# Opening of a two-layer transformer kernel: weights in three transfers, modulation split in two, scaled rows moved to VectorE, maxima placed among the V halves, gates placed later

## The diff under test

The weights of layer 0 come in three transfers (q, k, v), each with its semaphore, and ScalarE and VectorE round and split each as it comes. Only the two modulation columns that layer 0's first `ht` reads are loaded and multiplied in front; the other six are loaded behind the weights, multiplied by TensorE in the new step `init 6` (into O, not the side unit), and evicted by ScalarE. The scaled rows of the first batch's layer norm (`lnb`, batch 0) are computed by VectorE and no longer by ScalarE. In the first batch two of the four maxima come between the two V halves, two behind them, and the gates and the residual (`xp`) follow the first score step.

```diff
--- before.py
+++ after.py
@@ -91,13 +91,10 @@
             if mixture[0][1][0] == "down":
                 steps.append(mixture.pop(0))
 
-    for s in (("load",), ("init", 0), ("ln", 0), ("lnb", 0), ("init", 1), ("ht", 0), ("scb",),
-              ("proj0", 0), ("v0", 0), ("v0", 1), ("gates",), ("xp",)):
+    for s in (("load",), ("init", 0), ("ln", 0), ("init", 1), ("lnb", 0), ("init", 5), ("ht", 0), ("scb",),
+              ("proj0", 0), ("v0", 0), ("init", 6), ("max0", 0, 0), ("max0", 0, 1), ("v0", 1),
+              ("max0", 0, 2), ("max0", 0, 3), ("proj0", 1), ("init", 2)):
         add(0, *s)
-    for i in range(4):
-        add(0, "max0", 0, i)
-    add(0, "proj0", 1)
-    add(0, "init", 2)
     add(0, "mt0", 0)
     for k in range(total):
         for p in range(PAIRS):
@@ -105,6 +102,9 @@
             prev = (k, p - 1) if p else (k - 1, PAIRS - 1)
             for jc in range(NC):
                 add(k, "sc0", p, jc)
+                if k == p == jc == 0:
+                    add(0, "gates")
+                    add(0, "xp")
                 if jc:
                     add(k, "sum0", p, jc)
                 elif prev[0] >= 0:
@@ -410,11 +410,12 @@
         Y = side[:, 0, :].rearrange("p (c d) -> p c d", c=NC)
 
 
-        s_wq = sem("loaded_w0")
+        s_wq = [sem(f"loaded_w0_{q}") for q in "qkv"]
         s_small = sem("loaded_small")
         s_w1 = sem("loaded_w1")
         s_c = sem("loaded_c")
         s_bo = sem("loaded_output_bias")
+        s_mod0 = sem("loaded_mod_columns0")
         s_mod = sem("loaded_mod")
         s_wgate = sem("loaded_gate_weights")
         s_whi = sem("weights_rounded")
@@ -630,10 +631,12 @@
             ov = out.rearrange("b (c p) d -> b p c d", p=P)
             sp.dma_start(craw, cT).then_inc(s_c, 16)
             sp.dma_start(xin[:, :, :], xv[0]).then_inc(x_in.sem, 16)
-            for l in range(2):
-                sp.dma_start(rawm.rearrange("p (l k) d -> p l k d", l=2)[:, :, 2 * l:2 * l + 2, :],
-                             wmod[:, :, 3 * l:3 * l + 2, :]).then_inc(s_mod, 16)
-            sp.dma_start(raw0, wqkv0).then_inc(s_wq, 16)
+            sp.dma_start(rawm[:, 0:2, :], wmod[:, 0, 0:2, :]).then_inc(s_mod0, 16)
+            for q, landed in zip(w0_parts, s_wq):
+                sp.dma_start(raw0[:, q], wqkv0[:, q]).then_inc(landed, 16)
+            sp.dma_start(rawm[:, 4:6, :], wmod[:, 1, 0:2, :]).then_inc(s_mod, 16)
+            sp.dma_start(rawm.rearrange("p (l k) d -> p l k d", l=2)[:, :, 2:4, :],
+                         wmod[:, :, 3:5, :]).then_inc(s_mod, 16)
             for k in range(2):
                 sp.dma_start(wgate[:, :, k, :], wmod[:, :, 2 + 3 * k, :]).then_inc(s_wgate, 16)
             sp.dma_start(bo[:, :], bout0.partition_broadcast(P)).then_inc(s_bo, 16)
@@ -815,17 +818,23 @@
                 if n == 0:
                     act.wait_ge(s_const, 1)
                     act.activation(onesr[:, :], ones[:, :], COPY).then_inc(s_ones0, 1)
-                if n == 1:
-                    act.wait_ge(s_wq, 16)
-                    for q in w0_parts:
-                        act.activation(w0[:, 0, q], raw0[:, q], COPY).then_inc(s_whi, 1)
+                for part in {1: (0, 1), 5: (2,)}.get(n, ()):
+                    act.wait_ge(s_wq[part], 16)
+                    q = w0_parts[part]
+                    act.activation(w0[:, 0, q], raw0[:, q], COPY).then_inc(s_whi, 1)
+                if n == 6:
+
+                    act.wait_ge(s_pm, 2)
+                    mp = O[:, 0:6 * B].rearrange("p (k b) -> p k b", k=6)
+                    act.activation(modc[:, 2::2, :], mp[:, 0::2, :], COPY).then_inc(s_modc, 1)
+                    act.activation(modc[:, 3::2, :], mp[:, 1::2, :], ID, bias=1.0).then_inc(s_modc, 1)
 
             def ht(ph, l):
 
                 t, u, col = ph.k, unit(ph, "ht", l), ph.col
                 act.wait_ge(ht_ps[l].sem, ht_ps[l].at(ph.path, t))
-                if t == l == 0:
-                    act.wait_ge(s_modc, 2)
+                if t == 0:
+                    act.wait_ge(s_modc, 2 + 2 * l)
                 b, c = modc[:, 2 * l, col:col + 1], modc[:, 2 * l + 1, col:col + 1]
                 if l != 1:
                     to = hT if l < 3 else fTs[1 - ph.first]
@@ -833,6 +842,8 @@
                 act.activation(h32[:, :], u[:, 0, :], ID, bias=b, scale=c).then_inc(h32_up[l].sem, 1)
 
             def lnb(ph, n):
+                if ph.k == n == 0:
+                    return
                 src = normed(ph, n)
                 act.wait_ge(rstd_up[n].sem, rstd_up[n].at(ph.path, ph.k))
                 for c in range(NC):
@@ -994,12 +1005,13 @@
                 if n == 1:
 
                     dve.wait_ge(s_pm, 1)
-                    mp = side[:, 0, 0:8 * B].rearrange("p (k b) -> p k b", k=8)
-                    dve.tensor_copy(modc[:, 0::2, :], mp[:, 0::2, :]).then_inc(s_modc, 1)
-                    dve.tensor_scalar(modc[:, 1::2, :], mp[:, 1::2, :], 1.0, None, ALU.add).then_inc(s_modc, 1)
-                    for done, q in enumerate(w0_parts, 1):
-                        dve.wait_ge(s_whi, done)
-                        dve.tensor_tensor(w0[:, 1, q], raw0[:, q], as32(w0[:, 0, q]), ALU.subtract).then_inc(s_w0, 1)
+                    mp = side[:, 0, 0:2 * B].rearrange("p (k b) -> p k b", k=2)
+                    dve.tensor_copy(modc[:, 0, :], mp[:, 0, :]).then_inc(s_modc, 1)
+                    dve.tensor_scalar(modc[:, 1, :], mp[:, 1, :], 1.0, None, ALU.add).then_inc(s_modc, 1)
+                for part in {1: (0,), 5: (1, 2)}.get(n, ()):
+                    q = w0_parts[part]
+                    dve.wait_ge(s_whi, part + 1)
+                    dve.tensor_tensor(w0[:, 1, q], raw0[:, q], as32(w0[:, 0, q]), ALU.subtract).then_inc(s_w0, 1)
                 if n == 3:
 
                     dve.wait_ge(s_w1, 16)
@@ -1047,6 +1059,16 @@
                 dve.wait_ge(A.sem, A.n)
                 dve.tensor_scalar(negmean[:, :], mv[:, :, 0], -1.0, None, ALU.mult)
                 dve.tensor_scalar(ve[:, :], mv[:, :, 1], EPS, None, ALU.add).then_inc(ve_up[n].sem, 1)
+
+            def lnb(ph, n):
+
+                if ph.k or n:
+                    return
+                dve.wait_ge(rstd_up[0].sem, rstd_up[0].at(ph.path, 0))
+                for c in range(NC):
+                    i = dve.tensor_scalar(nrm[:, c, :], xin[:, c, :], rstd[:, c:c + 1], shift[:, c:c + 1],
+                                          ALU.mult, ALU.add)
+                i.then_inc(nrm_up[0].sem, 1)
 
             def ht(ph, l):
 
@@ -1311,7 +1333,7 @@
                         dve.tensor_tensor(acc[:, half_out, :], acc[:, half_out, :], vt[:, half_out, :], ALU.add
                                           ).then_inc(fout_up.sem, 1)
 
-            run(dve, {"init": init, "gates": gates_step, "ln": ln, "gain1": gain1, "ht": ht, "proj0": proj0,
+            run(dve, {"init": init, "gates": gates_step, "ln": ln, "lnb": lnb, "gain1": gain1, "ht": ht, "proj0": proj0,
                     "max0": max0, "zt": zt_step, "rz0": rz0_step,
                       "out0": out0, "gate0": gate0, "count": count, "full": full, "pos": pos, "proj1": proj1,
                       "max1": max1, "nat": nat, "weights": lo_parts, "post1": post1, "route": route, "gu": gu, "down": down}, [dve_a])
@@ -1329,10 +1351,10 @@
 
 
             pe.wait_ge(s_silu, 2)
-            pe.wait_ge(s_mod, 32)
-            mp = side[:, 0, 0:8 * B].rearrange("p (k b) -> p k b", k=8)
-            for k in range(8):
-                i = mm(mp[:, k, :], rawm[:, k, :], sT[:, k // 4, :])
+            pe.wait_ge(s_mod0, 16)
+            mp = side[:, 0, 0:2 * B].rearrange("p (k b) -> p k b", k=2)
+            for k in range(2):
+                i = mm(mp[:, k, :], rawm[:, k, :], sT[:, 0, :])
             i.then_inc(s_pm, 1)
             pe.wait_ge(s_modc, 2)
             pe.wait_ge(s_gconst, 22)
@@ -1352,6 +1374,14 @@
                 mm(o, w_hi, m_hi, stop=False)
                 mm(o, w_lo, m_hi, start=False, stop=False)
                 return mm(o, w_hi, m_lo, start=False)
+
+            def init(ph, n):
+
+                if n == 6:
+                    pe.wait_ge(s_mod, 32)
+                    for k in range(6):
+                        i = mm(O[:, k * B:k * B + B], rawm[:, 2 + k, :], sT[:, (2 + k) // 4, :])
+                    i.then_inc(s_pm, 1)
 
             def gates_step(ph):
                 u = claim(ph, "gates")
@@ -1441,6 +1471,8 @@
                 pe.wait_ge(p0_up.sem, p0_up.at(ph.path, t, NC * p + jc))
                 if p == 0:
                     pe.wait_ge(v0_up.sem, v0_up.at(ph.path, t, jc // 2))
+                if t == p == jc == 0:
+                    pe.wait_ge(s_modc, 4)
                 if jc == 0:
                     pe.wait_ge(oc0_up.sem, oc0_up.at(ph.path, t, p - 1))
                 for h in range(2):
@@ -1631,7 +1663,7 @@
                            start=fc == 0 and c == 0, stop=fc == FC - 1 and c == NC - 1, skip_group_check=True)
```

(2 more changed lines are left out.)

## The computation

```python
mod = (_silu(L0_c) @ L0_wmod).reshape(L0_c.shape[0], 6, 1, -1)
sa, ca, ga, sb, cb, gb = (mod[:, i] for i in range(6))
ga = (2 * (ga >= 0) - 1) * jnp.maximum(jnp.abs(ga), 0.25)
...
h = _layernorm(x) * (1 + ca) + sa
q, k, v = h @ Wq, h @ Wk, h @ Wv            # 8 heads of 64
attn = softmax(q @ k.T * SCALE)
x = x + ga * ((attn @ v) @ Wout + bout)
...
```

## Where the time went without the edit

| | us |
|---|---|
| time, median of 3 runs | 594.3 (593.84 to 595.72) |
| profiled execution, time | 596.34 |
| its slowest core, span | 594.6 |
| spans of the eight cores | 588.8 to 594.6 |
| TensorE busy | 558.0 (94%) |
| VectorE busy | 375.1 (63%) |
| ScalarE busy | 337.0 (57%) |
| GpSimd busy | 268.9 (45%) |

### Its profile

How to read it: one execution, slowest core, us unless ns; L and a number is a source line. 1 busy time by engine, 2 the same in 40 slices (tenths; PEclk the granted TensorE clock), 3 DMA queues, 4 the chain that set the end, 5 groups by cost and what they waited for, 6 DMA issues and landing times.

```text
span 594.6 us, 8727 instructions; the slowest of 8 cores (588.8 to 594.6 us)
## 1 busy us (share of the span) xinstructions
PE 558.0 (94%) x3164; PEld 351.4 (59%) x3164; DVE 375.1 (63%) x683; ACT 337.0 (57%) x508; POOL 268.9 (45%) x224
## 2 busy tenths in 40 slices
PE   7899999999999999899988999999999989999994
PEld 6544455545554556444455445366767767888884
DVE  4557856785678555858676775875643376755554
ACT  4356664676466555445546556756566655555651
POOL 3146643664456445455222012405234445566663
PEclk9899999999999999889999899999999997999998
DMA  7207650000000000000000000000000000000000
GB/s 175 77 0 191 202 142 1 1 2 17 2 2 0 1 1 0 2 0 2 2 0 1 2 0 1 2 0 1 1 1 2 1 1 0 15 5 1 1 1 24
DMA packets 11169, 13.04 MB, mean 22 GB/s; under 512 B 1360, under 2 KB 8944, under 8 KB 11120
## 3 DMA queue, kind: packets, MB, share of 16 engines
q1 hardware_dynamic: 11120, 12.41, 7.8%
HBM read 11.86 MB, written 0.55 MB: 21 GB/s over the span
## 4 chain that ended last, share of the span: by engine, by line
PE 64%; DVE 18%; issue 8%; ACT 6%; POOL 2%; DMA 1%; SPq 0%; POOLq 0%; ACTq 0%; DVEq 0%
PE ring L1322 38%; PE O L1322 13%; PE Y L1322 9%; DVE nm L1195 3%; DVE nm L1068 3%; PE Y L1418 2%; DMA Pt<-wqkv 1%; ACT nrm L839 1%; DVE st L1040 1%; DVE th L1270 1%; ACT th L961 1%; DVE acc L1292 1%; POOL rstd L733 1%; PE ring L1592 1%; ACT Pt L930 1%
## 5 line engine op out<-in xcount | busy, mean ns | idle before, releaser
L799 POOL TENSOR_TENSOR hs<-hs,th 128x512 f32<-128x512 f32 x64 | 93.3, 1459 | 100.2 <-DVE th L1270 100.1
L1322 PE MATMUL O<-Pt,V 128*64 128x512 f32 (+1 forms) x512 | 105.2, 621 | 0.0
L867 ACT ACTIVATE Pt<-ring 128x1024 f32<-128x1024 f32 x64 | 65.4, 1022 | 60.5 <-PE ring L1322 59.1
L1322 PE MATMUL ring<-hT,w 128*128 128x512 f32 (+1 forms) x336 | 93.9, 415 | 2.3 <-DVE w L1002 1.0
L1270 DVE SCALAR_TENSOR_TENSOR th<-th,ring 128x512 f32<-128x512 f32 x64 | 44.0, 687 | 80.6 <-ACT th L961 80.4
L1068 DVE TENSOR_REDUCE nm<-ring 128x2 f32<-128x1024 f32 x64 | 75.2, 1220 | 28.4 <-PE ring L1322 28.2
L930 ACT ACTIVATE Pt<-ring 128x1024 f32<-128x1024 f32 x64 | 65.1, 1023 | 41.3 <-PE ring L1322 41.0
L1322 PE MATMUL ring<-qk 64*128 64x512 f32 x512 | 84.1, 438 | 4.4 <-DVE nm L1068 2.0
L1195 DVE TENSOR_REDUCE nm<-ring 128x2 f32<-128x1024 f32 x64 | 76.1, 1221 | 18.5 <-PE ring L1322 18.2
L747 POOL TENSOR_TENSOR PS<-PS,Pt 128x1024 f32<-128x1024 f32 x32 | 76.4, 2387 | 16.4 <-ACT Pt L867 15.7
L1322 PEld LDWEIGHTS ring<-qk 64*128 64x128 f32 x512 | 44.7, 190 | 51.7 <-issue 24.6
(11 more groups left out here) (191 smaller groups left out, 740.0 us busy)
## 6 DMA issues: line engine op xcount, KB each, us to landing
wgu<-wgu SPq DMA_DIRECT2D x8, 512.0 KB, 10.8
wd<-wd SPq DMA_DIRECT2D x8, 256.0 KB, 11.6
biasd<-tabx SPq DMA_DIRECT2D x1, 2048.0 KB, 12.6
xin<-x SPq DMA_DIRECT2D x4, 256.0 KB, 3.1
Pt<-wqkv SPq DMA_DIRECT2D x1, 768.0 KB, 8.2
Pt<-wmod SPq DMA_DIRECT2D x2, 256.0 KB, 4.9
out<-acc SPq DMA_DIRECT2D x4, 128.0 KB, 1.8
wgate<-wmod SPq DMA_DIRECT2D x2, 128.0 KB, 7.2
```

What stands on the lines that cost most here:

```text
L799: pool.tensor_tensor(hs[:, turn(ph, n), :], hs[:, turn(ph, n), :], th[:, n % 2, :], ALU.mult).then_inc(hs_up.sem, 1)
L867: act.activation(Pt[:, jc, :, :], unit(ph, "sc0", p, jc)[:, :, :], EXP, scale=SCALE0).then_inc(p0_up.sem, 1)
L1322: return pe.matmul(o, lhsT, rhs, start=start, stop=stop, **k)
```

## Forecast, written ahead of the run

The prediction took the serial chain before the first score, about 28 us, as the bound. First projection 2.8 us earlier plus about 0.3 net behind it gave 3.1 to 3.3 us in all: 591.1 us, range 589.2 to 593.5.

## On the chip

New time over old: 0.9962, so close to no change.

The changed kernel takes 593.87 us (median of 12 runs) against 595.66 us for the kernel before in the same comparison (12 runs), 1.8 us less by the two medians. The ratio is 0.9962 with a 95% interval of 0.9947 to 0.9977, which is 2.3 us less (1.4 to 3.2). Ratios and means leave out executions in the chip's slower state, in which the cores of a die show a lower granted clock; here that is one of each twelve (623.90 and 637.66 us). In the table all rows but the first are averages over the eight cores, in us.

A forecast was written before the change was run, and what follows sets the result against it.

The forecast's parts named there:

- A shift of the first score moves the end by as much: Behind the first score TensorE is busy 94% of the span, so the end should move as much as the first score.
- The first projection at 11.0 us instead of 13.83, 2.8 us earlier: Layer-0 opening: split loads and VectorE's scaled rows put hT at about 10.2 and the first projection at 11.0, 2.8 us earlier.
- the layer norm ready at 7.98 us: First batch: scaled rows start from 7.98 us, about 1.0 on VectorE instead of ScalarE's 1.65, so the transpose ends near 10.
- the rounding of v (the last third of the weights) as the last wait: Before the first projection: ScalarE must round v, estimated landed at 9.6 us, before reading the transpose; hT at about 10.2.
- The rest of the opening 0.3 us shorter: First projection to first score, 13.9 us in the old order: overlap and gates less added products and waits, net about 0.3.
- 1.7 of overlap: Opening: maxima start after the first V half and overlap the second, about 1.7 us saved.
- 1.1 of gates: Opening: the gates go behind the first score, 1.1 us saved ahead of it.
- 1.0 for waits on ring units: Opening: ring units freed by VectorE and the second V eviction keep roughly 1 us of the overlap away.
- The six modulation products moved behind the first V half were to cost 1.5 us: Ahead of the maxima: 12 of the 16 modulation matmuls, about 1.5 us at the faster pace.
- The strongest way to the other side, a lower granted clock in new gaps,: Opening: 24 wide matmuls at 0.48 us, late products at 0.22 a matmul; 6.3 us more, 597 us; slower given 0.06.

## Looking back

### Why the prediction was right in direction and too high in size

By the ratio of 0.9962 (interval 0.9947 to 0.9977) the time fell by 2.3 us where 3.2 was forecast, and the measured 593.87 us lies above the forecast range of 589.2 to 593.5. The main cause of the measured gain is the new order of the steps: two of the four maxima between the V halves, and the gates behind the first score. With this order alone, in the kernel before, the ratio was 0.9969 (0.9944 to 0.9994). With the new loads, the split modulation and VectorE's rows, but the old order, it was 1.0008 (0.9986 to 1.0031): nothing. Over the timed executions the mean span of a core says the same: 1.9 us less with the order alone, 0.7 us more with the rest alone.

**A shift of the first score moves the end by as much: right, as far as the traces resolve it.** The stretch from the first score to the end of a core, averaged over eight cores, was 562.8 us before and 563.3 after. The first score moved by 2.12 us (28.08 to 25.96), the time by 2.3. With the order alone, with x landing first and with the late products moved on it was 563.2 to 563.6; in all of these the gates stand behind the first score. With the gates in front of it and the new loads it was 562.9. The cores of the trace before differ by more (560.0 to 566.8), so it is not shown whether the gates cost something behind the score.

**The first projection at 11.0 us instead of 13.83, 2.8 us earlier: this step failed.** Averaged over the cores it went from 14.05 to 12.98, 1.07 us. The forecast had the layer norm ready at 7.98 us and the transposes ended near 10, with the rounding of v (the last third of the weights) as the last wait. The 7.98 is an instant of one core, whose x was used from 4.92 us. That was the earliest of the eight: on average VectorE could start on x at 6.03 us before and at 6.32 after, on single cores not until 7.92. Of the 1.98 us between 11.0 and 12.98, 1.40 are this later x; the rest is a way from x to the first projection of 6.66 us where the forecast had 6.1. v was not the last wait: on all eight cores ScalarE was idle 1.1 to 2.4 us ahead of reading the transposes. Before, the landing of the weights was the last wait on four cores only. On three it was the eight modulation products, which started at 9.0 to 9.2 us and ended past 12.2, and on one ScalarE's scaled rows. After, x had no slack: on four cores the first projection follows it by 6.40 us.

The weights' own way to the first projection also grew, and the forecast did not have that. In the new kernel VectorE first makes, in its order, the split of q (its low part) and only then writes the rows. Before, the first projection stood 2.5 to 2.6 us behind the start of the rounding on the cores where the modulation products were not last. With the weights in one transfer but the rest of the change in place it stood 4.56 to 4.62 us behind it on every core: the rounding began at 9.8 us instead of 8.0, and the first projection was at 14.37. In the changed kernel itself this order cost 0.5 and 0.7 us on two cores (6.86 and 7.12 us from x instead of 6.40). With the transfers behind x held back until x had landed (used from 5.29 on average) the weights came later, the rounding began at 9.76, and the first projection was again at 14.37. So the front is worth 1.1 us: it now ends at the later of x + 6.4 us and the start of rounding + 4.6 us, and the two transfers share the queue. Whether x would be there at 4.92 us on all cores with lighter transfers behind it, and what the rows in front of the split of q would give, was not tried.

**The rest of the opening 0.3 us shorter: too low.** It became 1.05 us shorter (14.03 to 12.98). The order alone took 1.97 us off, where the forecast's terms gave 1.8 (1.7 of overlap and 1.1 of gates, less 1.0 for waits on ring units). The six modulation products moved behind the first V half were to cost 1.5 us; they take 1.41 us of TensorE and cost 0.92 in the new order, by the difference of 12.98 and 12.06, and 1.29 in the old. In the new order they cover the pause between the maxima (0.43 us with the order alone, none in the whole change), so a part of them is free. Moved on into the wait for mrow they cost 0.55 (12.61).

Part of these differences is TensorE's pace. The six matmuls of the first V half took 2.21 us on average in the whole change and 1.93 with the order alone (1.69 to 2.76 by core). Between cores where they took 1.7 to 1.9 us, the way from the first projection to the first score is 12.61 to 12.67 us in the whole change, 11.94 to 11.96 with the order alone and 12.15 to 12.17 with the products in the wait for mrow. At like pace the products thus cost about 0.7 us, and 0.2 in the wait.

**Loads and products cancel.** The products that the split put off give back most of what the earlier landing brought: 1.07 us won at the first projection, 0.92 lost behind it (about 0.7 at like pace). That is why the new order alone did almost as well as the whole.

**The strongest way to the other side, a lower granted clock in new gaps,** did not happen: the late products ran at 0.12 us a matmul on every core, not 0.22, and the wide matmuls behind them at 0.28. Behind the first maximum it went the other way. With the old order the granted clock fell to 0.50 among the maxima on three cores before (transposes of the maxima 1.09 us instead of 0.63, 6.73 us from the first maximum to the first score instead of 6.28) and on four with the new loads alone; in the six traces with the new order, the changed kernel's among them, the transposes took 0.63 or 0.64 us on all 48 cores. TensorE was busy 3.1 to 4.5 of the 6 us from 22 to 28 before and 4.6 to 4.8 after. Averaged over the cores, three of eight times 0.45 us, this is worth 0.17 us of the gain. The price that the forecast put on this rival was also too high: its own terms, 24 wide matmuls at 0.20 us more and the late products at 0.22 us a matmul instead of 1.5 us in all, make 5.9 us and not 6.3, and six of the 24 ran at 0.48 us already in the kernel before. Why they are slow stays open: they took 2.90 us on every core, on one with a recorded granted clock of 1.00 as on those at 0.50.

**The time itself.** The forecast subtracted 3.2 from 594.3 us, the median of three runs. The kernel before gave 595.66 us over twelve. With the measured ratio, 594.3 would have led to 592.0, within the range; the range was laid around an absolute time that rested on three runs. The forecast's own ratio, 591.1 to 594.3 or 0.9946, lies just outside the measured interval.

### What to carry to other kernels

When a change takes away the wait that ends last, the next one to read is not the idle time it had before but when it lands on all cores: the earliest of eight first uses of x (4.92 us) hid an average of 6.0, and after the change x set the first projection on at least half of the cores. Work that is put off to make a load shorter has to find a gap, or it costs on the chain what it freed; look for the place where the engine waits before moving it. When work moves to another engine (here the scaled rows to VectorE), read what stands in front of it in that engine's order: here the split of q did, and the weights' way to the first projection grew from 2.5 to 4.6 us. Filling a long VectorE stretch with TensorE work by changing the order alone, with no change in loads, was the cheapest part and gave nearly the whole gain (ratio 0.9969 of 0.9962).

### What the runs showed of the hardware

The same 256 KB transfer of x, second in the queue, took 3.6 us from issue to landing on one core and 6.2 on another of the same execution (before), and 4.0 to 6.7 after, on average 4.7 and 5.1. With nothing issued behind it until it had landed, it took 3.8 to 4.2 us on all eight cores, 4.0 on average. Transfers issued later thus slow an earlier one here, by 0.7 to 1.0 us on average, as one traced execution of each kernel shows it. The Trainium skill, "DMA: Bandwidth & Descriptors", section on queues, rings and completion order, says that each DMA engine takes the descriptors of a ring in order, but that a later one may finish its write before an earlier one. The spread of x's landing agrees with overlapping transfers; no run here shows one transfer overtaking another.

Holding back has its price: the first weights were rounded from 9.76 us on instead of 7.97, for an x that could be used 1.0 us earlier. The Trainium skill, "DMA: Bandwidth & Descriptors", in its anatomy of one DMA, says that the DMA engines wait on no semaphore and that such a wait is the issuing sequencer's. The traces agree: SyncE's wait held back all that was behind it, and the weights were issued from 5.4 to 5.8 us on, by core, instead of 2.25.

The granted clock fell among the maxima to 0.50 of full speed, the lower of the two levels (1.2 GHz), on 3 of 8 cores before and on 4 of 8 with the new loads alone, and on none after. TensorE had waited there between the matmuls of the maxima, on the other cores too. The four transposes of the maxima took up to 1.09 us there instead of 0.63, and the six matmuls of the second projection 2.24 to 2.93 us instead of 1.66.
